# Spectral filter over 16 images: late tiles folded from PSUM, turns in another bank, three tiles in the pause

### What is the reference?

```python
x_proj = jnp.einsum('mc,bchw->bmhw', w_in, x)
fs = jnp.fft.fftshift(jnp.fft.fft2(x_proj, norm='ortho'), axes=(-2, -1))
mag_avg = jnp.abs(fs).mean(axis=1)
energy = ...           # high frequencies of mag_avg, summed in 180 bins of angle
peak_angles = ...      # the two highest peaks of the smoothed energy
gain = ...             # 1.2 near a peak angle, 0.8 at other high frequencies, 1 elsewhere
x_enh = jnp.fft.ifft2(jnp.fft.ifftshift(fs * gain[:, None], axes=(-2, -1)), norm='ortho').real
out = jnp.einsum('cm,bmhw->bchw', w_out, x_enh)
return x + out
```

### What was edited?

Turned tiles of the second half of an image stay in PSUM, and VectorE folds them from there; `late_rows` is gone, and the operands of the fold are read in another order. Turns go to bank 7, beside the filtered rows, or to bank 6 where the next step filters rows; a projection waits only for the last turn in bank 6. Both halves of an expansion come before the turn, and the fold stands between the two additions of a step. Three tiles instead of two are projected in the pause, with fewer idle products there; the idle products ahead of projections 12 to 15 go, and three follow each projection of a step without expansion. The loads of the next batch's first tiles are issued among the last stores.

```diff
-AHEAD = 2
-WARM_BEFORE = {8: 16, 12: 4, 13: 4, 14: 4, 15: 4}
+AHEAD = 3
+WARM_BEFORE = {8: 16}
+FILTERED_IN = {s: ROWS_AT[e] for s, pairs in enumerate(EXPANDS) for e in pairs if e in ROWS_AT}
+TURN_BANK = [6 if t >= AHEAD and t + 1 in FILTERED_IN else 7 for t in range(TILES)]
+def last_turn(bank, end):
+    return max([t + 1 for t in range(end) if TURN_BANK[t] == bank], default=0)
+STORES_BETWEEN = 4
...
-        late_rows = sb("late_rows", [P, M, ROWS])
-        tr = ps[:, 6, 2 * W:4 * W].rearrange("p (r n) -> p r n", r=2)
+        turns = {bank: ps[:, bank, 2 * W:4 * W].rearrange("p (r n) -> p r n", r=2) for bank in (6, 7)}
...
-                for t in range(TILES):
-                    if b.number > 0 and t >= SPARE:
+                for t in range(SPARE if b.number > 0 else 0, TILES):
+                    if b.number > 0:
...
+                spare = 0
                 if b.number > 0:
                     for n in range(issued, PAIRS):
                         store(b.before(), n)
+                        while (b.number + 1 < B and spare < SPARE
+                               and n >= ADDED[TILES - SPARE + spare, NK - 1] - 1 + STORES_BETWEEN):
+                            load(b.after(), spare)
+                            spare += 1
+                if b.number + 1 < B:
+                    for t in range(spare, SPARE):
+                        load(b.after(), t)
...
+            def wait_until_read(b, turned_tiles):
+                if turned_tiles > TILES // 2:
+                    pe.wait_ge(folded, b.at(TILES // 2, turned_tiles - TILES // 2))
+                elif turned_tiles > 0:
+                    pe.wait_ge(xt_written, b.at(TILES // 2, turned_tiles))
             def project(b, t):
-                if t >= 1:
-                    pe.wait_ge(xt_written, b.at(TILES, t))
+                wait_until_read(b, last_turn(6, t))
             def turn_tile(b, t):
                 pe.wait_ge(pc_copied, b.at(TILES, t + 1))
+                tr = turns[TURN_BANK[t]]
+                if TURN_BANK[t] == 7:
+                    wait_until_read(b, last_turn(7, t))
+                    if b.number > 0 and t >= AHEAD:
+                        filtered = max(FILTERED_IN[s] for s in FILTERED_IN if s <= t)
+                        pe.wait_ge(y_copied, b.before().at(BLOCKS, filtered + 1))
-            def filter_rows(b, block):
+            def filter_rows(b, block, new=None, s=0):
+                if new and s > 0:
+                    wait_until_read(new, last_turn(7, s))
...
                 for s in range(TILES + 1 if new else TILES):
                     pairs = EXPANDS[s] if old else ()
-                    if pairs:
-                        expand(old, pairs[0], 0)
-                    if old and new and ahead <= s - 1:
+                    for e in pairs:
+                        expand(old, e, 0)
+                        expand(old, e, 1)
+                        if e == pairs[0] and new and ahead <= s - 1:
+                            turn_tile(new, s - 1)
+                        if e in ROWS_AT:
+                            filter_rows(old, ROWS_AT[e], new, s)
+                    if old and new and not pairs:
                         turn_tile(new, s - 1)
-                    for e in pairs:
-                        if e != pairs[0]:
-                            expand(old, e, 0)
-                        expand(old, e, 1)
-                        if e in ROWS_AT:
-                            filter_rows(old, ROWS_AT[e])
                     if new and ahead <= s < TILES:
                         if old and s in WARM_BEFORE:
-                            pe.wait_ge(xt_written, new.at(TILES, s))
+                            wait_until_read(new, s)
                             keep_warm(WARM_BEFORE[s], 6)
                         project(new, s)
+                        if old and not EXPANDS[s]:
+                            pe.wait_ge(added, old.at(PAIRS, PAIRS - 2))
+                            keep_warm(3)
...
                     for t in range(AHEAD):
                         project(b, t)
-                        keep_warm(4)
+                        keep_warm(2)
                         turn_tile(b, t)
-                        keep_warm(6)
-                    keep_warm(2)
+                    keep_warm(1)
                     back(b.before())
...
             def write_turned(b, t):
-                if t > TILES // 2:
-                    act.wait_ge(folded, b.at(TILES // 2, t - TILES // 2))
-                to = xt[:, :, ROWS * t:ROWS * t + ROWS] if t < TILES // 2 else late_rows[:]
...
-                    if old and new and ahead <= s - 1:
+                    if old and new and ahead <= s - 1 < TILES // 2:
                         write_turned(new, s - 1)
...
                 def fold(t):
-                    dve.wait_ge(xt_written, new.at(TILES, t + 1))
+                    dve.wait_ge(transposed, new.at(TILES, t + 1))
+                    dve.wait_ge(xt_written, new.at(TILES // 2, TILES // 2))
                     h = ROWS * (TILES - 1 - t)
-                    upper = xt[:, :, h:h + ROWS]
-                    nc.vector.tensor_tensor(xt[:, :, 64 + h:64 + h + ROWS], upper, late_rows[:], ALU.subtract)
-                    nc.vector.tensor_tensor(upper, upper, late_rows[:], ALU.add).then_inc(folded, 1)
+                    by_rows = lambda rows: rows.rearrange("p m (j r) -> p r j m", r=2)
+                    upper, lower = by_rows(xt[:, :, h:h + ROWS]), by_rows(xt[:, :, 64 + h:64 + h + ROWS])
+                    late = turns[TURN_BANK[t]].rearrange("p r (j m) -> p r j m", j=BANDS)[:, :, :, 0:M]
+                    nc.vector.tensor_tensor(lower, upper, late, ALU.subtract)
+                    nc.vector.tensor_tensor(upper, upper, late, ALU.add).then_inc(folded, 1)
...
                     for e in pairs[0:1]:
                         add(2 * e)
-                        add(2 * e + 1)
                     if new and TILES // 2 <= s - 1:
                         fold(s - 1)
+                    for e in pairs[0:1]:
+                        add(2 * e + 1)
```

More of the change, by code:

```diff
@@ L313, in before, with after @@
                 return Batch(self.number - 1)
+            def after(self):
+                return Batch(self.number + 1)
         def batches(step):
@@ L398, in turn_tile, with keep_warm @@
                 mm.then_inc(transposed, 1)
-            def keep_warm(products, bank=7):
+            def keep_warm(products, bank=5):
                 for _ in range(products):
@@ L568, in write_turned @@
                 act.wait_ge(transposed, b.at(TILES, t + 1))
-                if t > TILES // 2:
-                    act.wait_ge(folded, b.at(TILES // 2, t - TILES // 2))
-                to = xt[:, :, ROWS * t:ROWS * t + ROWS] if t < TILES // 2 else late_rows[:]
-                rows = to.rearrange("p m (j r) -> p r j m", r=2)
-                src = tr.rearrange("p r (j m) -> p r j m", j=BANDS)[:, :, :, 0:M]
+                rows = xt[:, :, ROWS * t:ROWS * t + ROWS].rearrange("p m (j r) -> p r j m", r=2)
+                src = turns[TURN_BANK[t]].rearrange("p r (j m) -> p r j m", j=BANDS)[:, :, :, 0:M]
                 nc.scalar.copy(rows, src).then_inc(xt_written, 1)
@@ L595, in stream @@
                         copy_projected(new, s)
-                        if not old:
+                        if not old and s < TILES // 2:
                             write_turned(new, s)
```

### Where does the old version spend its time?

The page is one execution under the profiler, slowest core; times in us unless marked ns, Lnnn a source line. Parts: engine busy times, 40 slices in busy tenths (PEclk is TensorE's granted clock), DMA queues, the critical chain, the costliest instruction groups (busy, mean ns, idle before and its releaser), DMA issues.

```text
span 1513.2 us, 32870 instructions
## 1 busy us (share of the span) xinstructions
PE 1257.9 (83%) x14462; PEld 824.0 (54%) x14462; DVE 891.0 (59%) x1461; ACT 377.5 (25%) x961; POOL 0.2 (0%) x4
## 2 busy tenths in 40 slices
PE   7887888878888887888878888788888878888775
PEld 3654646555465554745546465554645546555463
DVE  0465674646647465565656746566474665656558
ACT  2322223232132322323222232321323213232220
POOL 0000000000000000000000000000000000000000
PEclk9999999999999999999999999999999999999988
DMA  9879799897989979899797998989899798997929
GB/s 363 328 287 417 298 385 395 327 416 301 408 340 378 417 293 415 334 379 414 298 413 305 380 411 305 417 305 409 351 362 416 298 415 336 376 415 284 415 115 379
DMA packets 144604, 540.95 MB, mean 357 GB/s; under 512 B 12752, under 2 KB 13136, under 8 KB 144336
## 3 DMA queue, kind: packets, MB, share of 16 engines
q1 hardware_dynamic: 144464, 538.87, 90.4%
HBM read 270.39 MB, written 268.44 MB: 356 GB/s over the span
## 4 chain that ended last, share of the span: by engine, by line
PE 64%; DVE 25%; ACT 4%; issue 3%; DMA 2%; SPq 2%; DVEq 0%; ACTq 0%
PE ps L437 20%; DVE x_slots L674 16%; PE ps L386 9%; PE ps L418 8%; PE ps L397 5%; PE ps L403 4%; PE ps L535 4%; PE ps L486 4%; PE ps L495 4%; PE ps L506 4%; DMA x_slots<-in_x 2%; ACT spectrum L634 2%; ACT late_rows L575 2%; SPq L332 2%; PE ps L518 1%
## 5 line engine op out<-in xcount | busy, mean ns | idle before, releaser
L674 DVE TENSOR_TENSOR x_slots<-ps,x_slots 128x1024 f32<-128x1024 f32 x512 | 602.5, 1218 | 254.5 <-PE ps L437 254.5
L437 PE MATMUL ps<-room,w_out_sb 32*128 32x256 f32 x4096 | 338.8, 418 | 127.9 <-DVE x_slots L674 127.9
L437 PEld LDWEIGHTS ps<-room,w_out_sb 32*128 32x128 f32 x4096 | 178.3, 185 | 250.2 <-issue 246.3
L386 PE MATMUL ps<-x_slots,w_in_sb 128*32 128x256 f32 x4096 | 274.4, 385 | 4.6 <-DMA x_slots<-in_x 3.9
L403 PE MATMUL ps<-mats_sb 128*128 128x256 bf16 x1358 | 192.6, 275 | 31.3 <-ACT late_rows L575 27.0
L565 ACT COPY projected<-ps 128x256 f32<-128x256 f32 x256 | 95.3, 372 | 381.4 <-PE ps L386 381.4
L403 PEld LDWEIGHTS ps<-mats_sb 128*128 128x128 bf16 x1358 | 123.0, 98 | 80.9 <-ACT late_rows L575 42.6
L386 PEld LDWEIGHTS ps<-x_slots,w_in_sb 128*32 128x32 f32 x4096 | 107.8, 109 | 103.7 <-issue 42.3
L418 PE MATMUL ps<-mats_sb,spectrum 128*128 128x128 f32 x1024 | 150.5, 290 | 14.0 <-ACT spectrum L634 11.3
L418 PEld LDWEIGHTS ps<-mats_sb,spectrum 128*128 128x128 f32 x1024 | 126.0, 194 | 56.6 <-issue 38.1
L397 PE MATMUL ps<-mats_sb,projected 128*128 128x128 f32 x512 | 112.1, 301 | 32.1 <-ACT projected L565 32.1
(11 more groups left out here) (54 smaller groups left out, 630.1 us busy)
## 6 DMA issues: line engine op xcount, KB each, us to landing
x_slots<-in_x SPq DMA_DIRECT2D x256, 1024.0 KB, 15.9
out<-x_slots SPq DMA_DIRECT2D x512, 512.0 KB, 10.3
bin_counts_sb<-in_bin_counts SPq DMA_DIRECT2D x1, 1150.5 KB, 18.7
mats_sb<-in_mats SPq DMA_DIRECT2D x1, 482.0 KB, 3.5
w_out_sb<-in_w_out_t SPq DMA_DIRECT2D x8, 16.0 KB, 11.5
theta_sb<-in_theta SPq DMA_DIRECT2D x1, 65.0 KB, 10.8
reach_sb<-in_reach SPq DMA_DIRECT2D x1, 65.0 KB, 11.4
w_in_sb<-in_w_in_t SPq DMA_DIRECT2D x1, 16.0 KB, 3.2
```

Of the source, the lines that this page charges most:

```text
L386: mm = nc.tensor.matmul(pj[BAND * j:BAND * j + BAND, :], w_in_sb[:, k, :], xs[:, b.slot(t), k, 2 * W * rows:2 * W * rows + 2 * W], start=( ...
L437: mm = nc.tensor.matmul(expanded[n % 3][:, bank, columns], w_out_sb[rows, e, P * k:P * k + P], y_sb[block % 4][rows, :], start=True, stop= ...
L674: nc.vector.tensor_tensor(rows, expanded[n % 3], rows, ALU.add).then_inc(added, 1)
```

### How long did it take before?

| what | value |
|---|---|
| time, median of 3 runs | 1517.73 us (1515.62 to 1518.61) |
| profiled execution, its own time | 1515.18 us |
| its span | 1513.2 us |
| TensorE matmul (PE) busy | 1257.9 us, 83% |
| VectorE (DVE) busy | 891.0 us, 59% |
| ScalarE (ACT) busy | 377.5 us, 25% |
| granted TensorE clock, mean | 0.992 of full |
| moved by DMA | 540.95 MB, mean 357 GB/s, 417 GB/s in the fullest of 40 slices |
| share of 16 DMA engines, main queue | 90.4% |
| chain that ended last | PE 64%, DVE 25%, ACT 4%, issue 3%, DMA 2% |

### Did it help?

Change in run time: -5.4%.

The kernel after takes 1434.97 us (1432.07 to 1436.98, 4 runs) against 1516.67 us of the kernel before beside it; the ratio is 0.9462, 95% interval 0.9437 to 0.9488. That is 82 us less, and 5 us more than was forecast. The profiled execution took 1434.21 us, its span is 1432.4 us, and the mean granted clock is 0.987.

What follows compares the result with a forecast made beforehand. A chain alternating between TensorE and VectorE, not traffic, was taken to bound most batches. Gains of 4.5, 1.5 and 1.2 us less 0.5 give 6.7 us per batch, 100 us in 15; less 12 us allowance: 1430 us, range 1400 to 1472.

Steps and rivals of the forecast that it cites:

- The tail: Behind a batch's last addition: shrinks from 10.5 us to about 6 us, a gain of 4.5 us per batch.
- The early stream: Steps before step 9: 1.5 us per batch from turns moved under additions, 1.2 us from tile 2 projected in the pause.
- the order of the steps: Early steps: expansions end before the turn, 0.37 us of turn moves under the addition, 1.5 us over five steps.
- the tile moved into the pause: Tile 2 leaves the stream for the pause; two steps become bound by VectorE, a gain of 1.2 us per batch.
- From step 9 on VectorE is already full: Late steps: 14 additions and four folds took 19.4 us; no gain there, 0.5 us lost to slower folds.
- The fold's own price: VectorE's folds that read PSUM may be a little slower: 0.5 us lost per batch.
- The allowance for late loads and the clock: Whole kernel: 12 us taken off for clock dips and late loads, those of tiles 11 to 15 leaving after 19 stores.
- The slower side: Stream's first third: fewer idle products drop the clock to 1.2 GHz every batch, ending near 1565 us; chance of slower 0.05.

### Why was the prediction right in its time and wrong in several terms?

The forecast was 1430 us (1400 to 1472), the measurement 1434.97. It had named the right mechanism, a chain that alternates between TensorE and VectorE and gets shorter in the stream and its tail. But it had put the chain's gain at 100 us, where 147 were measured, and late loads with clock dips at 12 us, where 67 were measured. That these two misses nearly cancel is luck.

**The main cause.** The chain of engines got 147 us shorter: with each store writing only half of its bytes, so that hardly a load comes late (2.6 us of waits), the kernel before took 1515.3 us and the kernel after 1368.1 us. Late loads took 67 us back (1435.0 with whole stores against 1368.1). Inside the 147 us the new order of a step, with both halves of an expansion ahead of the turn and the fold between the additions, is the largest piece: with the old order put back the kernel with halved stores took 98 us more (1466.2 us), some 88 by the order itself and the rest by a lower clock. The folds straight from PSUM, with the copy and the projection's wait for it gone, come next: with ScalarE's copies and that wait put back it took 61 us more (1429.5 us). By batch, that is by image, in batches at full clock and with halved stores (us):

| stretch | before | after | after, old order of a step | after, copies and their wait |
|---|---|---|---|---|
| transform to first expansion | 28.3 | 28.3 | 28.3 | 28.8 |
| first expansion to last addition | 53.15 | 48.02 | 52.16 | 48.67 |
| last addition to next transform | 10.53 | 5.96 | 7.68 | 8.84 |
| sum | 91.95 | 82.25 | 88.10 | 86.31 |

Of the 9.7 us between the first two columns, the order accounts for 5.85 us and the copies with their wait for 3.5, without the 0.5 us that they cost in the pause and that the kernel before did not pay. The idle products ahead of projections 12 to 15 are part of the tail's gain too: with copies and wait back, but without these products, a tile of the tail takes 2.56 us and not 3.02 as before. They were not tried alone, so the pieces cannot be expected to add up exactly.

**The tail: right.** The prediction took 4.5 us off the 10.5 us between the last addition and the next transform. Free of late loads it fell from 10.53 to 5.96 us, by 4.6. With them it is 7.61 us in the mean. It had reasoned that a tile would take 2.0 us (1.93 measured) and that the projection of tile 13 would go under the last addition. That holds: with halved stores it starts 0.7 us ahead of the end of the last addition, where it had started 1.5 us behind it, and with the old order put back 1.0 us behind it.

**The early stream: right in its sum.** It took 1.5 us for the order of the steps and 1.2 us for the tile moved into the pause, 2.7 us. Counted from the first expansion, the projection of tile 7 starts at 20.85 us with halved stores where it started at 23.67 us, 2.8 us earlier. With the old order it starts at 22.46 us, so the order gives 1.6. The other term is not shown: with two tiles in the pause and whole stores the projection of tile 6 came 0.6 us later and that of tile 7 only 0.2, while the copies and their wait, to which the prediction gave nothing in these steps, put tile 7 back by 1.15 us (22.00).

**"From step 9 on VectorE is already full": wrong.** From step 9 on a step has two expansions and four additions. The prediction gave these steps no gain and a loss of 0.5 us for slower folds. From the first of their 14 additions to the end of the last they took 20.74 us before and 19.79 us with halved stores, 0.95 us less with one fold more in between. Another 1.4 us came in step 8, between the projection of tile 7 and that first addition (8.74 and 7.38 us), to which no term was given. So the order of a step was priced at 1.5 us and is worth 5.85. This window of the kernel before holds the last 14 additions and the folds among them (window, us, busy of PE, PEld, DVE, ACT and POOL, clock, DMA share, GB/s):

```profile
757.00:778.70 21.70, 16.47 (x198) 9.31 (x198) 17.39 (x21) 3.79 (x10) 0.00 (x0) 1.00 1.03 413
```

VectorE was busy for 80% of it (17.39 of 21.70 us). In each of two steps it stood idle for 1.28 us, until the expansion that the turn had cut in two was done. The timeline of VectorE in such a step, before and then after with halved stores (start us, us, what, [idle before <- releaser]):

```profile
764.28 2.35 DVE L674 TENSOR_TENSOR x_slots<-ps,x_slots 128x1024 f32<-128x1024 f32 x2 [1.28 <-PE ps L437]
```

```profile
362.60 1.22 DVE L710 TENSOR_TENSOR x_slots<-ps,x_slots 128x1024 f32<-128x1024 f32 x1 [0.51 <-PE ps L472]
```

The prediction had put 14 additions and four folds into 19.4 us. In the trace they stand from 757.98 to 779.13 us, 21.2 us; an interval of 19.4 us that ends with the last addition begins 1.4 us behind the start of the first and leaves out the fourth fold. The turn on the way cost 0.37 us, and the cut made the expansion itself 0.2 us longer, which no term priced. The page shows this for the whole kernel, the line before and then after:

```profile
L437 PE MATMUL ps<-room,w_out_sb 32*128 32x256 f32 x4096 | 338.8, 418 | 127.9 <-DVE x_slots L674 127.9
```

```profile
L472 PE MATMUL ps<-room,w_out_sb 32*128 32x256 f32 x4096 | 297.6, 403 | 99.4 <-DVE x_slots L710 98.4
```

The same 4096 products keep TensorE busy for 41 us less.

**The fold's own price: too low, and harmless.** A fold's instruction takes 391 ns out of PSUM and in the new order of its operands, against 287 ns before, 0.2 us per tile and 1.6 us per batch. The steps had room for it, since VectorE was not full. The Trainium skill (VectorE: DVE Perf Modes, The TRN2 errata) gives `120 + FD` against `58 + FD` cycles at 0.96 GHz for a source in PSUM and one in SBUF, 65 ns apart as an estimate; the trace has 104 ns, with a change of access pattern in it, and the measurement decides.

**The allowance for late loads and the clock: over five times too small.** The prediction took 12 us for both, because transfers were 1297 us at the full rate. It named the place, the loads of tiles 11 to 15 behind the 19th store, but priced it as an accident. It is a regular cost: 4.3 us per batch in the mean, 67 us in all. A batch moves 33.55 MB, 80.5 us at 417 GB/s, and the chain had come down to 82.25 us; the measured batch is 86.8 us. With only 2 us between the two, there is no room for stretches below the full rate; that this is how the 4.3 us arise is read from the traces, and was not tried by itself.

**Where the loads stand: not priced at all.** The prediction gave no term to the loads of the next batch's first tiles, which are now issued among the stores. With them put back behind the last store the kernel took 1468.6 us, 34 us more: the pause grew by 2.4 us per batch, as its first projection waited for its load and the clock dipped there in nine of the 15 batches. As the kernel before was not held up by loads (with halved stores it took 1515.3 us), I take this part for one that keeps what the others gain; alone it was not tried.

**The slower side: did not come.** A clock at 1.2 GHz through the stream's opening was feared for want of idle products. The granted clock fell in the opening of 3 of the 15 batches, for a short stretch, as it had in 2 of 15 before; with halved stores such a batch took 1.2 us longer. Over the kernel it is 0.987, with 15 idle products fewer in the pause. The third tile costs or brings nothing that can be told beside late loads: with two tiles and the old idle products the kernel took 1439.2 us.

### What carries over to other kernels?

When an engine's gaps are counted, count busy time in a window of the trace over whole periods of the loop and not from the number of instructions between two marks; a gap of 1.3 us per step was hidden by a badly chosen start. Once a chain comes within a few per cent of the time that the bytes need, the order in which loads and stores are issued is worth a term of its own (34 us here, beside 67 us that late loads still cost): price it, and measure the chain by itself with part of the bytes left out. Work that the next engine waits for should be issued in one piece, and what nobody waits for behind it, and a buffer whose reader is slow belongs in a bank that the next producer doesn't need. And before a run's loss is put down to the part that was undone, look at the clock in its batches: about a tenth of what the old order of a step cost was clock.

### What did the runs show of the hardware?

A high DMA share is not a full rate. Two windows of the kernel after (window, us, busy of five engines, clock, DMA share, GB/s):

```profile
659.00:674.00 15.00, 14.36 (x200) 12.54 (x204) 5.60 (x20) 6.58 (x18) 0.00 (x0) 1.00 1.01 374
674.00:687.00 13.00, 11.19 (x110) 7.72 (x103) 9.04 (x26) 4.26 (x9) 0.00 (x0) 1.00 1.02 405
```

The share is 1.0 at 374, at 405 and, in the late stream, at 418 GB/s. The low rates fall into stretches where single loads stand among stores: 374 GB/s above, and in the kernel before 311 to 332 GB/s at a share of 0.96 to 0.98, from 40 to 52 us behind the transform in five of its batches without a clock dip. Whether the mix or the short queue does it was not separated.

An expansion of 16 products cut in two by a turn took 1.30 us instead of 1.09. The clock fell more often in the run where each projection waited for the fold: with idle gaps of 0.87 us per tile ahead of the projections of the tail, the mean granted clock was 0.953, against 0.987 in the kernel after, which has the same idle products but no such gap. The kernel before has gaps of 0.48 us there, with four idle products behind each, and its clock fell in none of its 15 tails. Whether the gap's length or the idle products make the difference was not separated.
